# Attention score blocks in 64-row TensorE tiles, running states for the second attention product, another order of work and a written-out loop

## What was changed

- `chunks` keeps high and low in separate tiles; the two heads lie in rows 0 to 63 and 64 to 127, and every block is three matmuls of 64 rows for each head, the heads in turn. A step's first product is built in two chunks ahead of the projection of s and one behind it.
- The second masked product is built only for the four diagonal blocks (`diagonals`). The rows before the diagonal come from states: e^T v of each block of 128 rows (`states`), added up on VectorE (`running_states`), and multiplied with the weights in `values`.
- The high and low splits are one instruction each instead of two or four.
- `og` and the tile under `okn`, `wT` and `pv` are separate; squares and the gating product go head by head.
- The order of the projections, of the additions to `acc` and of the second half of the reciprocal is changed, and the loop over the pairs is written out.

The core of the diff:

```diff
-CHUNKS = [[(0, 0, 0)], [(1, 0, P)], [(3, P, 2 * P), (2, 0, 2 * P)]]
-CHUNK_AT = [0, 512, 896]
-CHUNK_LEN = [512, 384, 384]
-KEY_AT = [0, 512, 896, 896 + 2 * P]
+CHUNKS = [[(0, 0, 0)], [(3, 0, 3 * P), (1, P, P)], [(2, 0, 2 * P)]]
+CHUNK_AT = [0, 512, 1024]
...
-        left = sb("left", [P, 2, T], F32R)
-        right_hi = sb("right_hi", [P, 2, T], F32R)
-        right_lo = sb("right_lo", [P, 2, T], F32R)
+        left_hi = sb("left_hi", [P, T], F32R)
+        left_lo = sb("left_lo", [P, T], F32R)
...
-        flat = og[:, :, :].rearrange("p g c -> p (g c)")
+        flat = sb("flat", [P, 2 * T])
         okn = flat[:, 0:T]
         wT = okn
...
         def each_pair(eng, step):
-            for j in range(B):
-                step(j, 0, j, j == 0, False)
-            with eng.Fori(1, PAIRS - 1) as p:
+            for p in range(PAIRS):
                 for j in range(B):
-                    step(p * B + j, p, j, False, False)
-            for j in range(B):
-                step((PAIRS - 1) * B + j, PAIRS - 1, j, False, j == B - 1)
+                    step(p * B + j, p, j, p + j == 0, p == PAIRS - 1 and j == B - 1)
         def at(n, k):
...
                 pool.wait_ge(raw_wo_in, (p + 1) * 16)
                 split(raw_wo, wo_hi[:, :, :], wo_lo[:, :, :], wo_hi_ready, wo_ready, p + 1)
-            def mask_diagonals(n, which):
-                for h in range(2):
-                    wait(pool, chunk_act, 4 * n + 2 * which + h + 1)
-                    nc.gpsimd.tensor_tensor(causal[:, h, 0:P], causal[:, h, 0:P], mask[:, 0, :],
-                                            ALU.mult).then_inc(masked, 1)
+            def mask_diagonals(n):
+                wait(pool, chunk_act, 2 * n + 1)
+                nc.gpsimd.tensor_tensor(causal[:, 0, 0:P], causal[:, 0, 0:P], mask[:, 0, :],
+                                        ALU.mult).then_inc(masked, 1)
+                wait(pool, chunk_act, 2 * n + 2)
+                both = causal[:, 0, CHUNK_AT[1]:CHUNK_AT[1] + 2 * P]
+                nc.gpsimd.tensor_tensor(both, both, mask[:, 0:2, :].rearrange("p a t -> p (a t)"),
+                                        ALU.mult).then_inc(masked, 1)
             def factor(n):
...
                                  (vg_hi[:, k, :], vg_lo[:, k, :]), k == 0, k == KT - 1)
                 mm.then_inc(proj_done, 1)
-            def chunks(n, which):
...
+                              start=False, stop=False)
+                for h in range(2):
+                    mm = pe.matmul(banks[h][:, out], left_hi[HALF[h], i * P:(i + 1) * P], right_hi[HALF[h], first:last],
+                                   start=False, stop=True)
+                return mm
+            def chunks(n):
+                wait(pe, diag_masked, n)
+                for c in range(2):
+                    for i, col, first in CHUNKS[c]:
+                        mm = blocks((okb, tb) if c == 1 else ch, i, col, first, T)
+                    mm.then_inc(chunk_done, 1)
+            def last_chunk(n):
+                pe.wait_ge(chunk_act, 2 * n + 1)
+                pe.wait_ge(chunk_dve, 4 * n + 1)
+                for i, col, first in CHUNKS[2]:
+                    mm = blocks(ch, i, col, first, T)
+                mm.then_inc(chunk_done, 1)
+            def diagonals(n):
+                for i in range(TT):
+                    mm = blocks(ch, i, i * P, i * P, (i + 1) * P)
+                mm.then_inc(diag_done, 1)
+            def states(n, j):
+                pe.wait_ge(v_ready, 4 * n + 4)
+                for i in range(TT - 1):
                     for h in range(2):
-                        bank = (okb, tb)[h] if c == 1 else ch[h]
-                        if c == 0:
-                            wait(pe, chunk_dve, 8 * n + 4 * which - 1 + h)
-                        elif c == 2:
-                            pe.wait_ge(chunk_act, 4 * n + 2 * which + h + 1)
-                        for i, col, first in CHUNKS[c]:
-                            out = bank[:, col:col + T - first]
-                            pe.matmul(out, left[:, h, i * P:(i + 1) * P], right_hi[:, h, first:T],
-                                      start=True, stop=False)
-                            mm = pe.matmul(out, left[:, h, i * P:(i + 1) * P], right_lo[:, h, first:T],
-                                           start=False, stop=True)
-                        mm.then_inc(chunk_done, 1)
+                        mm = pe.matmul(tb[HALF[h], i * P:(i + 1) * P], e[:, i, DK * h:DK * (h + 1)],
+                                       v[:, j % 2, i, h * DV:(h + 1) * DV], start=True, stop=True)
+                mm.then_inc(states_done, 1)
             def out_rows(n):
...
             def values(n, j):
...
-                pe.wait_ge(v_ready, 4 * n + 4)
+                pe.wait_ge(diag_masked, n + 1)
                 wait(pe, added, 4 * n)
                 for t in range(TT):
                     for h in range(2):
-                        for i in range(t + 1):
-                            at = KEY_AT[i] + (t - i) * P
-                            c = (2 * (t % 2) + h) * P
-                            mm = pe.matmul(ob[t // 2][:, c:c + P], causal[:, h, at:at + P],
-                                           v[:, j % 2, i, h * DV:(h + 1) * DV], start=(i == 0), stop=(i == t))
-                    if t % 2:
-                        mm.then_inc(o_done, 1)
+                        pe.matmul(ob[h][:, t * P:(t + 1) * P], causal[:, h, t * P:(t + 1) * P],
+                                  v[:, j % 2, t, h * DV:(h + 1) * DV], start=(t == 0), stop=False,
+                                  skip_group_check=True)
+                pe.wait_ge(state_ready, 3 * n + 3)
+                for t in range(1, TT):
...
+                mm.then_inc(o_done, 1)
             def transpose_e(m):
...
                             project(n + 1, i, b1, pair1)
-                pe.wait_ge(left_ready, 2 * (2 * n) + 2)
-                pe.wait_ge(right_ready, 2 * (2 * n) + 2)
+                pe.wait_ge(left_ready, 2 * n + 1)
+                pe.wait_ge(right_ready, 2 * n + 1)
                 pe.wait_ge(e_ready, n + 1)
-                chunks(n, 0)
+                chunks(n)
                 next_project(S)
+                last_chunk(n)
+                next_project(VG)
                 slots(n)
                 if not first:
                     out_rows(n)
-                next_project(VG)
+                next_project(VG + 1)
                 pe.wait_ge(okn_ready, n + 1)
                 transpose4(tb, [okn[:, t * P:(t + 1) * P] for t in range(TT)]).then_inc(ok_done, 1)
-                next_project(VG + 1)
                 if at(n, 0) or at(n, 1):
                     transpose_x(n + 2)
                 if not first:
@@ -549,12 +582,13 @@
                 pe.wait_ge(pv_ready, n + 1)
                 transpose4(okb, [pv[:, 2 * t:2 * t + 2, :].rearrange("p h m -> p (h m)") for t in range(TT)])\
                     .then_inc(pvT_done, 1)
+                states(n, j)
                 next_project(VG + 2, VG + 3)
-                pe.wait_ge(left_ready, 2 * (2 * n) + 4)
-                pe.wait_ge(right_ready, 2 * (2 * n) + 4)
+                pe.wait_ge(left_ready, 2 * n + 2)
+                pe.wait_ge(right_ready, 2 * n + 2)
                 if at(n, 0) or at(n, 1):
                     pe.wait_ge(xlo_ready, (n + 3) * KT)
-                chunks(n, 1)
+                diagonals(n)
                 next_project(Q, K)
...
-                for h in range(2):
-                    nc.scalar.copy(left[HALF[h], h, :], src[HALF[h], :]).then_inc(left_hi_ready, 1)
+                nc.scalar.copy(left_hi[:, :], src).then_inc(left_hi_ready, 1)
             def high_right(src):
-                for h in range(2):
-                    for half in (h, 1 - h):
...
                 for half in range(2):
-                    act.wait_ge(o_done, 2 * n + half + 1)
-                    for g in range(4):
-                        sq = nc.scalar.activation(squares[:, 4 * half + g, 0:DV],
-                                                  ob[half][:, g * P:(g + 1) * P], ACT.Square, scale=DV ** -0.5,
-                                                  accum_out=ss[:, 4 * half + g:4 * half + g + 1])
+                    if half:
+                        act.wait_ge(og_ready, 2 * n + 1)
+                    for t in range(TT):
+                        g = 2 * t + half
+                        sq = nc.scalar.activation(squares[:, g, 0:DV], ob[half][:, t * P:(t + 1) * P], ACT.Square,
+                                                  scale=DV ** -0.5, accum_out=ss[:, g:g + 1])
                     sq.then_inc(sq_done, 1)
...
-                for h in range(2):
...
+                dve.wait_ge(left_hi_ready, turn + 1)
+                nc.vector.tensor_tensor(left_lo[:, :], src, left_hi[:, :].bitcast(F32), ALU.subtract)\
+                    .then_inc(left_ready, 1)
             def low_right(src, turn):
...
+                dve.wait_ge(right_hi_ready, turn + 1)
```

(170 more changed lines are left out.)

11 lines of the change are left out of this document (2 added, 9 removed).

## What the kernel has to compute

```python
z = jax.lax.cumlogsumexp(s, axis=2)
g = jnp.exp(jnp.concatenate([z[:, :, :1], z[:, :, :-1]], axis=2) - z)
p = jnp.exp(s - z)
def step_k(hk, x):
    q_t, k_t, p_t, g_t = x
    hk = hk * g_t[:, :, None, :] + k_t[..., None] * p_t[:, :, None, :]
    return (hk, jnp.einsum('bhk,bhkm->bhm', q_t, hk))
_, okT = jax.lax.scan(step_k, hk0, (qT, kT, pT, gT))
pvT = jax.nn.softmax(okT, axis=-1)
def step_v(hv, x):
    pv_t, v_t, p_t, g_t = x
    hv = hv * g_t[..., None] + p_t[..., None] * v_t[:, :, None, :]
    return (hv, jnp.einsum('bhm,bhmv->bhv', pv_t, hv))
_, ovT = jax.lax.scan(step_v, hv0, (pvT, vT, pT, gT))
...
o = o * jax.lax.rsqrt(jnp.mean(jnp.square(o), axis=-1, keepdims=True) + EPS) * g_norm_weight
o = o * (g * jax.nn.sigmoid(g))
return o.reshape(b, t, VALUE_DIM) @ Wo
```

## Baseline

| What | Value |
|---|---|
| Time, median of 3 (lowest to highest) | 2198.46 us (2197.83 to 2201.05) |
| Profiled execution: time, span | 2199.38 us, 2197.7 us |
| TensorE matmul busy, share of the span | 2087.7 us, 95% |
| VectorE busy | 1539.1 us, 70% |
| ScalarE busy | 974.7 us, 44% |
| GpSimd busy | 548.3 us, 25% |
| 200 to 360 us, inside the attention: TensorE, VectorE, ScalarE, GpSimd busy | 158.62, 113.97, 68.70, 48.64 us |
| granted TensorE clock in that stretch | 1.00 |

### Profiler output for the unedited kernel

The page is one execution under the profiler, slowest core; times in us unless marked ns, Lnnn a source line. Parts: engine busy times, 40 slices in busy tenths (PEclk is TensorE's granted clock), DMA queues, the critical chain, the costliest instruction groups (busy, mean ns, idle before and its releaser), DMA issues. The chain is left out here.

```text
span 2197.7 us, 32758 instructions
## 1 busy us (share of the span) xinstructions
PE 2087.7 (95%) x11316; PEld 1545.1 (70%) x11316; DVE 1539.1 (70%) x2451; ACT 974.7 (44%) x2236; POOL 548.3 (25%) x630
## 2 busy tenths in 40 slices
PE   7999999999999999999999977999999979999996
PEld 6787887887878887888888764434333357877774
DVE  4776776766767766767667775999999555555557
ACT  3444443443443434444444331788888832121110
POOL 3132241251251242242242113212222011111111
PEclk9999999999999999999999986999999999999998
DMA  4000100100100100100000000111110010000002
GB/s 153 1 1 10 35 1 11 34 1 11 34 10 1 34 10 1 34 10 17 19 10 1 1 1 15 24 24 29 25 29 18 7 30 29 14 29 23 20 14 77
DMA packets 58440, 46.55 MB, mean 21 GB/s; under 512 B 14416, under 2 KB 47184, under 8 KB 58320
## 3 DMA queue, kind: packets, MB, share of 16 engines
q1 hardware_dynamic: 58320, 44.85, 6.8%
HBM read 32.78 MB, written 4.19 MB: 17 GB/s over the span
## 5 line engine op out<-in xcount | busy, mean ns | idle before, releaser
L1275 DVE TENSOR_REDUCE x_nm<-x_ps 128x1 f32<-128x512 f32 x512 | 322.0, 683 | 27.7 <-PE x_ps L1084 25.6
L1252 ACT ACTIVATE x_prob<-x_ps 128x512 f32<-128x512 f32 x512 | 278.6, 604 | 62.9 <-PE x_ps L1106 62.4
L356 POOL TENSOR_TENSOR a_causal<-a_causal,a_mask 128x128 f32<-128x128 f32 x128 | 68.5, 545 | 594.2 <-ACT a_causal L618 592.7
L64 PE MATMUL a_ps<-a_vg_hi,a_xT_lo 128*128 128x512 f32 x512 | 209.2, 409 | 1.0 <-DVE a_vg_lo L810 1.0
L65 PE MATMUL a_ps<-a_vg_lo,a_xT_hi 128*128 128x512 f32 x512 | 200.2, 391 | 0.0
L66 PE MATMUL a_ps<-a_vg_hi,a_xT_hi 128*128 128x512 f32 x512 | 200.2, 391 | 0.0
L1084 PE MATMUL x_ps<-x_ks,x_qs 64*128 64x512 f32 x512 | 196.6, 478 | 2.7 <-DVE x_nm L1275 2.4
L1106 PE MATMUL x_ps<-x_qs,x_ks 64*128 64x512 f32 x512 | 185.1, 451 | 4.5 <-ACT x_prob L1252 4.4
L469 PE MATMUL a_ps<-a_right_hi,a_left 128*128 128x256 f32 (+2 forms) x512 | 166.4, 341 | 21.7 <-issue 16.5
L1084 PEld LDWEIGHTS x_ps<-x_ks,x_qs 64*128 64x128 f32 x512 | 84.0, 194 | 133.5 <-DVE x_nm L1275 83.8
L596 ACT CAST a_right_hi<-a_og 64x512 fp32r<-64x512 f32 x128 | 79.3, 619 | 194.4 <-DVE a_og L784 192.0
(11 more groups left out here) (159 smaller groups left out, 4597.0 us busy)
## 6 DMA issues: line engine op xcount, KB each, us to landing
a_raw_vg<-in_L_attn_Wv_dram SPq DMA_DIRECT2D x8, 512.0 KB, 4.1
a_raw_vg<-in_L_attn_Wg_dram SPq DMA_DIRECT2D x8, 512.0 KB, 6.3
a_raw_qks<-in_L_attn_Wo_dram SPq DMA_DIRECT2D x8, 512.0 KB, 3.6
out_dram<-acc SPq DMA_DIRECT2D x8, 512.0 KB, 3.3
x_ks<-x_ks SPq DMA_DIRECT2D x30, 128.0 KB, 2.3
x_xrows<-acc SPq DMA_DIRECT2D x13, 256.0 KB, 2.8
acc<-in_x_dram SPq DMA_DIRECT2D x3, 1024.0 KB, 9.8
f_raw_down<-in_L_ffn_down_w_dram SPq DMA_DIRECT2D x11, 256.0 KB, 2.9
```

What stands on the lines that cost most here:

```text
L64: pe.matmul(out, w_lo, x_hi, start=start, stop=False)
L1252: nc.scalar.activation(prob[:, s % 4, par, :], score_bank(q, s, par), ACT.Exp, scale=X_SCALE).then_inc(exp_done[par], 1)
L1275: nc.vector.tensor_reduce(nm[:, q % 2, i % 4, par, i // 4:i // 4 + 1], max_bank(u, q, i, par), AX.X, ALU.max, negate=True).then_inc(max_re ...
```

## Forecast, written ahead of the run

The prediction took TensorE to bound the attention: 2198 us, less 109 for 32 shorter steps, less 13 for waits for issue, plus 2 for later masks and the drain, gave 2078 us, with a range of 2048 to 2122 us.

## Timing with the edit

The edit saved 3.5% of the run time.

| | before | after |
|---|---|---|
| Time, median | 2198.32 us (2197.83 to 2201.05, 4 runs) | 2121.84 us (2120.6 to 2122.47, 4 runs) |
| Ratio, 95% interval | | 0.9649 (0.9632 to 0.9666) |
| Span of the profiled execution | 2197.7 us | 2120.7 us |
| VectorE busy, ScalarE busy | 1539.1, 974.7 us | 1383.0, 780.3 us |
| A usual step, from one slot sum (the product of `slots`) to the next | 39.7 us | 37.4 us |

What follows compares the result with a forecast made beforehand.

Steps and rivals of the forecast that it cites:

- TensorE bounds the attention: Middle of the attention: TensorE busy 158.6 of 160 us, VectorE 114, so TensorE savings come off the time without new waits.
- The four parts: Per step on TensorE: v product 1.8 us, state products 1.4 to 2.0, first chunks 1.8 to 2.5, diagonal blocks 0.8 to 1.6.
- 64-row tiles on different rows overlap: Two heads on separate array halves: a pair of 512 columns costs about 0.34 us, against some 0.46 one by one.
- A step saves 3.4 us and 32 steps 109: Attention steps: TensorE saving of 2.1 to 4.2 us, say 3.4 us a step, taken as 109 us in 32 steps.
- The written-out loop gives 13 us: Ahead of the chunks: writing out the loop removes seven waits for issue, 16.5 us together, of which 13 are counted.
- VectorE and ScalarE keep up: In the attention they lose work too, by splits of one instruction and half of the masks, so they should keep up.
- GpSimd's later masks and the drain cost 2 us: Squares start after the whole v product; GpSimd's masks come within tenths of a microsecond of the slot sum; 2 us with drain.
- The strongest way to a slower kernel: Every step waits 5.2 us at its start for written-out code: 166 us, about 2255 us; chance of slower overall 0.04.

## Afterwards

### Why the prediction was right in direction and 44 us off in size

The main cause of the measured gain: TensorE bounds the attention, and its step fell from 39.7 to 37.4 us, because four parts of it hold less TensorE work, 7.15 us instead of 10.02. The second causal product became four diagonal blocks and running states (blocks, value product and state products 4.86 us, before 7.00), and the first one is built in pairs of 64-row tiles (2.29 us, before 3.02). The shorter steps are about 67 us of the 76.5, 9.6 are the loop. But this holds only together with the lighter splits and the new order. With the second product changed alone, written out, the kernel took 2201.5 us, and with the whole change but the splits cut in as many instructions as before 2202.5 us: either way no gain over the 2197.4 us of before. What the 64-row tiles give by themselves wasn't run.

- *TensorE bounds the attention, so that what a step saves there comes off the time, if no new wait takes its place.* Right, and the condition carried the whole result. In the kernel after TensorE is busy for 160.00 of 160 us; in the two kernels just named it is busy for 153.2, and waits for ScalarE's copies or VectorE's splits.
- *The four parts come to 5.8 to 7.9 us instead of 10.0, a saving of 3.4 us.* They measured 7.15 us, a saving of 2.87; in the range, but above the middle. The 3.4 stood above the middle too, 3.15, of its own range of 2.1 to 4.2, with no reason given. The value product with its states measured 2.57 + 0.80 = 3.37 us (I had 3.2 to 3.8), the first chunks 2.29 (1.8 to 2.5), the blocks 1.49 (0.8 to 1.6).
- *64-row tiles on different rows overlap.* Right: a pair of 512 columns costs 0.23 us. I had read 0.34 us off the cross attention, where the pair stands just behind a change of tile shape.
- *A step saves 3.4 us and 32 steps 109.* This is the step that failed: the size of the term. A usual step saved 2.33 us, which is 34 us less in 32 steps. Of the missing 1.07 us, 0.53 lie in the four parts and 0.54 in what stands around them, which the sum put at nothing. Left out was the price of a change of tile shape. Splitting the blocks in two runs, with the same work, made three steps in four 0.34 us longer, and the new step goes into 64-row tiles and back to the full-height projections three times, about 1.0 us a step or 33 us in all (3 x 0.34 x 32, an estimate and rather a high one, as the kernel before has a longer first start behind its value product too; part of it is in the 7.15 us, the rest in the projections behind). The Trainium skill, TensorEngine Tiling (Array Packing), Key Properties, says that a change of the tiling mode drains TensorE; the longer distances at the change agree with that, with 0.34 us in and out as this kernel's price. Another 0.3 us of the step is the output projection, 5.46 us before and 5.78 after, where its third tile starts 0.34 us behind the matmul ahead of it instead of 0.23, just as the first addition ends. The transposes ahead of the state products take 0.17 us more, and a wait of 0.26 us ahead of the slot sum is gone.
- *The written-out loop gives 13 us, out of 16.5 us of waits for issue.* It gave 9.6 us alone. Only 10.3 of the 16.5 us stood at the loop's jumps back; with the loop written out and nothing else changed, waits of 5.2 and 0.9 us for issue are still there.
- *VectorE and ScalarE keep up.* Right, with no price put on it. It was the condition on which everything hung: in three steps of four the last split ends 1.5 us ahead of the chunks (570.20 against 571.70 us), and the cut splits used that up and more. In every fourth step nothing is left of it, as VectorE's scan takes 4.40 us instead of 1.21 beside GpSimd's work on weights (1.94 us at most in the kernel before), and that step costs 0.1 us more.
- *GpSimd's later masks and the drain cost 2 us.* The masks cost nothing in a usual step; the slot sum, which waited 0.26 us for them before, no longer waits, with one more projection ahead of it. But the first two steps lost 2 us where they should have gained about 4.5, with waits of 7.1 us for the low parts of x instead of 3.2.
- *The strongest way to a slower kernel, slow fetching of the written-out code.* It didn't happen: the wait for issue is gone. Its size, 5.2 us a step, was also read off a wait of the last step that has nothing to do with the loop. What could really undo the gain were two things that I didn't name: late splits (80.7 us with the splits cut) and late copies (with the second product changed alone, 22.8 us of waits for ScalarE's copy beside 20.4 for late splits).

That two of the four residual additions stand ahead of the row sum is worth 39.6 us, given the new order of projections: with all four behind it the kernel took 2161.5 us. What moving the projection between the score chunks is worth by itself wasn't run. With the second product changed alone, where the chunks stand together, the trace shows the wait that it hides: 1.0 us for ScalarE's copy in three steps of four.

### What to carry to other kernels

When TensorE's work in a step shrinks, the other engines' chains between two of its parts don't shrink with it; look at how long before its use each operand is ready in the trace (here 1.5 us in three steps of four and nothing in the fourth), and count what the change does to that slack. An engine at 75% busy (119.87 of 160 us) can still hold up one at 100%. Splits and copies by half or quarter of the rows cost their full time each, so lay operands out such that one instruction covers all rows; and gather small tiles of one shape in few runs, as each change of shape has its price.

### What the runs showed of the hardware

- 64-row tiles of two heads start together even when three matmuls of one head stand ahead of the other's in the program: 2121.55 us against 2121.84, and the timeline lists them at the same start. The Trainium skill, TensorE: Matmul & The Clock Gate, Part 3, says that matmuls start and end strictly in program order; this trace differs, and the measurement decides. TensorEngine Tiling (Array Packing) of the Trainium skill, Key Properties, says that tiles operate independently; with that the trace agrees.
- With the second product changed alone the full-height blocks of 128 columns, each with a weight load of its own, start 0.11 us apart; a pair of 64-row tiles of 128 columns takes the same 0.11 us. At 512 columns both cost 0.23 us.
- The hardware loop, six passes of four steps, cost 9.6 us; its trace has a wait for issue at each of the five jumps back, 10.3 us together.
- A scan of 128x512 on VectorE took 1.21 us alone and 4.40 us where it started 0.3 us behind a GpSimd instruction on 128x2048 that took 3.60 us.
